# Self-attention's first batch projected by column groups with two transfer queues, and the last weight loads placed ahead of the stack transfers

## The chip, the cores and the metric

One core of a Trainium2 chip runs the whole kernel. The metric is the device time of one execution in microseconds (us), as a median of several runs. The core has a matrix engine (TensorE, PE in the profile), VectorE (DVE), ScalarE (ACT), GpSimd (POOL) and SyncE (SP). Each runs its own list of instructions in the order in which it is written, and waits for the others at semaphores. A transfer (DMA) is issued from an engine's queue and carried out by 16 shared DMA engines.

## What is computed

A decoder layer on 16 batches of 224 tokens with 512 features: self-attention (16 heads of 32, rotary positions, causal mask), cross-attention on a context of 750 rows per batch, and a feed-forward with ternary weights, each on a layernorm of its input and added to it.

```python
x = x + _L0_attn_ref(_layernorm(x, axis=-1), L0_attn_w_qkv, L0_attn_w_out)
x = x + _L0_xattn_ref(_layernorm(x, axis=-1), ctx_1024, L0_xattn_Wq, L0_xattn_Wk, L0_xattn_Wv)
x = x + _L0_ffn_ref(_layernorm(x, axis=-1), L0_ffn_w_gate, L0_ffn_w_up, L0_ffn_w_down)
```

## The kernel before

Three stages follow each other: `self_attention`, `cross_attention`, `feed_forward`, each ended by a barrier of all engines. Products are made in split precision: a value is written as a high part (a cast on ScalarE, names with `hi`) and a low part (VectorE's subtraction, names with `lo`), and a product is three passes of matmuls, hi by hi, low by hi, hi by low.

Self-attention runs a software pipeline over the batches. `whole_run` calls `body(b)` on every engine for b from -1 to 16; `body(b)` does the attention of batch b in four groups of four heads (the index s or c), the q, k and v projections of batch b+1, the output projection of batch b-1 and the layernorm of batch b+2. Every engine has its own `body`, written out by hand in the order in which that engine runs it; there is no scheduler.

For one batch the steps are these. VectorE takes the row statistics, GpSimd the reciprocal standard deviation (L43 to L280), and y is turned by TensorE (L630). `project_qk(b, c, n)` makes q (n=0) and k (n=1) of head group c with 12 matmuls each (L623) into `work`. `rope` multiplies on VectorE (L506, L507) and GpSimd (L290, L292); `qk_high` on ScalarE (L374) and `qk_low` on GpSimd (L307) split the result into `parts`. SP's `stack` (L208) then copies `parts` to `stacked` in 16 transfers of 112 KB for each pair of groups, so that one matmul does all products of the split. `half_scores` (L693, L694) reads `stacked`; VectorE masks and takes the maximum (L517), ScalarE the exponentials (L384, L387), GpSimd normalises (L300, L301), TensorE turns the probabilities (L707), ScalarE and VectorE copy them out (L395, L527), and `attend` (L717, L720) and `project_out` (L623) end the batch.

Four weight matrices of 1 MB (q, k, v, out) come through the two buffers `w_raw0` and `w_raw1` (L184) and are split by `weights_high` (ACT L350) and `split_weights` (DVE L473), each as one instruction of 128x2048. Later `w_raw` also takes a 768 KB piece of the feed-forward's weights per batch, of which ScalarE sums the magnitudes (L409), counted by `w_abs_ready`. At the end `w_raw` takes the cross-attention's `w_q` (L250) and `w_k` (L258), of which `fold_query_key` (PE L661) makes one folded matrix in the last batch, b = 15.

The lines of SP's `body` that order the last loads are these:

```python
                if ahead and before:
                    stack(b + 1, 0)
                if static and b == B - 2:
                    sp.wait_ge(w_abs_ready, B - 1)
                    sp.dma_start(w_raw[0][:], w_q.rearrange("(c p) n -> p c n", p=128)).then_inc(next_w_loaded, 16)
```

In `cross_attention` TensorE sums w_total (L1512), projects the query (L1425), then makes the scores (L1425), whose operand `qt` VectorE splits in two halves (L1318).

## Time and profile before

| | us |
|---|---|
| median of 3 runs | 1412.84 (1411.8 to 1413.33) |
| the profiled execution's own time | 1415.94 |
| its span, first to last instruction | 1414.1 |
| PE busy in it | 1362.1 (96%) |
| DVE, ACT, POOL busy | 1017.6 (72%), 815.0 (58%), 498.5 (35%) |
| mean granted clock of TensorE | 0.989 |

Self-attention takes about the first 611 us, cross-attention reaches to about 1060 us, and the rest is the feed-forward. In rows of the timeline the columns are: start in us, duration in us, engine, line, operation, what is written <- what is read, shapes, count, and in brackets the idle time of the engine before it with what ended it. SPq is SP's transfer queue; its duration is the time taken for issuing.

### The profile page before, as it was taken

To read this page: it belongs to the slowest core of one execution; us is meant where nothing else is said; L and a number is where in the kernel's file an instruction comes from. 1 tells how busy PE (TensorE), PEld (TensorE's weight loads), DVE (VectorE), ACT (ScalarE), POOL (GpSimd) and SP (SyncE) were. 2 spreads that over 40 slices of the span, in tenths; PEclk is the share of its full clock that TensorE was granted. 3 is DMA by queue.
4 is the path that set the end of the run, shared out by engine and by line. 5 is a ranking of instruction groups with operands and counts; after the bars stand their busy time and mean duration, and the time that the engine had idled before them with its cause. 6 is when DMAs were issued, how large, how long until landed. Compare 5 with 4: busy or idle time off the path is not lost. (4 is left out here: it accounts for less than half of the span.)

```text
span 1414.1 us, 30115 instructions
## 1 busy us (share of the span) xinstructions
PE 1362.1 (96%) x9786; PEld 1080.8 (76%) x9786; DVE 1017.6 (72%) x2975; ACT 815.0 (58%) x2100; POOL 498.5 (35%) x802
## 2 busy tenths in 40 slices
PE   5899999999999998989999999999998999999998
PEld 5788888888888886579999999999996444444443
DVE  4566666667666666458677776777765988888886
ACT  2577777776777766544344434444342666676765
POOL 3677777777777776201000000000000111111110
PEclk9799999999999999999999999999999999999999
DMA  6666666666666668457655666556555211122221
GB/s 195 168 168 174 170 176 173 174 166 165 165 165 171 172 172 223 152 175 211 206 176 181 197 215 198 170 181 202 198 181 164 98 67 67 67 69 73 80 67 45
DMA packets 110379, 220.44 MB, mean 156 GB/s; under 512 B 12832, under 2 KB 44048, under 8 KB 110320
## 3 DMA queue, kind: packets, MB, share of 16 engines
q1 hardware_dynamic: 110320, 219.70, 53.7%
q8 instruction: 32, 0.52, 0.2%
q14 instruction: 27, 0.22, 0.0%
HBM read 132.61 MB, written 28.31 MB: 114 GB/s over the span
## 5 line engine op out<-in xcount | busy, mean ns | idle before, releaser
L384 ACT ACTIVATE sa_probs<-sa_scores,sa_neg_max 112x224 f32<-112x224 f32 x256 | 116.5, 455 | 65.0 <-DVE sa_neg_max L517 65.0
L517 DVE CUSTOM_DVE_ANT_0 sa_scores<-sa_scores,sa_mask 112x224 f32<-112x224 f32 (+1 forms) x512 | 151.7, 367 | 0.1
L300 POOL TENSOR_TENSOR sa_probs<-sa_probs,sa_rsums 112x896 f32<-112x896 f32 x64 | 107.7, 1682 | 101.5 <-DVE sa_rsums L523 101.5
L43 POOL TENSOR_TENSOR rs_tmp<-mean_var,newton 112x2 f32<-112x2 f32 x32 | 6.3, 198 | 378.2 <-DVE mean_var L1297 372.8
L527 DVE COPY sa_probs_t<-sa_turned 112x336 f32<-112x336 f32 x128 | 64.3, 502 | 96.9 <-PE sa_turned L707 96.9
L43 POOL TENSOR_TENSOR tile_tmp<-tile_mean_var,tile_newton 128x1 f32<-128x1 f32 x28 | 5.4, 192 | 301.8 <-DVE tile_mean_var L1748 250.7
L1425 PE MATMUL ca_bank<-ca_pt_hi,ca_ctx_hi 125*128 125x224 f32 x384 | 105.3, 274 | 2.2 <-DVE ca_pt_lo L1343 2.2
L1425 PE MATMUL ca_bank<-ca_pt_lo,ca_ctx_hi 125*128 125x224 f32 x384 | 105.2, 274 | 0.0
L1425 PE MATMUL ca_bank<-ca_pt_hi,ca_ctx_lo 125*128 125x224 f32 x384 | 105.2, 274 | 0.0
L1926 PE MATMUL ff_down_psum<-ff_down_w,ff_h_t 128*128 128x512 bf16 x448 | 101.3, 379 | 0.3 <-ACT ff_h_t L1714 0.3
L707 PE MATMUL sa_turned<-identity,sa_probs 112*112 112x112 f32 x768 | 96.4, 262 | 5.1 <-POOL sa_probs L301 4.7
L707 PEld LDWEIGHTS sa_turned<-identity,sa_probs 112*112 112x112 f32 x768 | 81.2, 135 | 18.9 <-POOL sa_probs L301 5.1
L387 ACT ACTIVATE sa_probs<-sa_scores,sa_neg_max 112x112 f32<-112x112 f32 x256 | 92.8, 363 | 0.0
L290 POOL TENSOR_TENSOR sa_swapped<-sa_swapped,sa_sin 128x448 f32<-128x448 f32 x64 | 73.6, 1150 | 53.4 <-DVE sa_swapped L507 53.4
L1425 PE MATMUL ca_bank<-ca_ctx_t_hi,ca_qt_hi 128*112 128x376 f32 (+1 forms) x256 | 85.3, 333 | 1.3 <-DVE ca_qt_lo L1318 1.3
L1425 PE MATMUL ca_bank<-ca_ctx_t_lo,ca_qt_hi 128*112 128x376 f32 (+1 forms) x256 | 85.5, 334 | 0.0
L1425 PE MATMUL ca_bank<-ca_ctx_t_hi,ca_qt_lo 128*112 128x376 f32 (+1 forms) x256 | 85.5, 334 | 0.0
L1926 PEld LDWEIGHTS ff_down_psum<-ff_down_w,ff_h_t 128*128 128x128 bf16 x448 | 43.7, 98 | 53.1 <-issue 0.5
L1132 ACT CAST ca_ut_hi<-ca_bank 128x448 fp32r<-128x448 f32 x32 | 17.1, 536 | 111.8 <-PE ca_bank L1425 111.8
L395 ACT COPY sa_probs_t<-sa_turned 112x336 f32<-112x336 f32 x128 | 57.8, 452 | 41.2 <-PE sa_turned L707 39.2
L1792 DVE TENSOR_REDUCE ff_h_max<-ff_h 128x1 f32<-128x512 f32 x112 | 76.2, 680 | 1.1
L1425 PEld LDWEIGHTS ca_bank<-ca_pt_hi,ca_ctx_hi 125*128 125x128 f32 x384 | 73.7, 192 | 2.6 <-DVE ca_pt_lo L1343 2.6
(216 smaller groups left out, 4384.6 us busy)
## 6 DMA issues: line engine op xcount, KB each, us to landing
sa_stacked<-sa_parts SPq DMA_DIRECT2D x512, 112.0 KB, 2.3
early<-in_context_t SPq DMA_DIRECT2D x32, 750.0 KB, 7.5
early<-in_context SPq DMA_DIRECT2D x32, 750.0 KB
x<-x_out SPq DMA_DIRECT2D x32, 448.0 KB, 4.3
sa_w_raw<-in_w_pieces SPq DMA_DIRECT2D x16, 768.0 KB, 6.5
ca_w_piece<-in_w_pieces SPq DMA_DIRECT2D x16, 768.0 KB, 5.0
x_in<-in_x SPq DMA_DIRECT2D x16, 448.0 KB, 4.1
sa_x_res<-in_x SPq DMA_DIRECT2D x16, 448.0 KB, 4.9
```

Source lines behind the costliest of these rows:

```text
L290: nc.gpsimd.tensor_tensor(swapped[c % 2][:], swapped[c % 2][:], sin[:], ALU.mult).then_inc(rope_product, 1)
L300: nc.gpsimd.tensor_tensor(probs[gp][:, :, 0:2 * T], probs[gp][:, :, 0:2 * T], late, ALU.mult)
L384: nc.scalar.activation(probs[gp][:, h, 0:2 * T], scores[0:T, h, 0:2 * T], ACT.Exp, scale=-1.0, bias=neg_max[gp][:, G + h:G + h + 1], accum ...
L387: last = nc.scalar.activation(probs[gp][:, h, 2 * T:3 * T], scores[0:T, h, 2 * T:3 * T], ACT.Exp, scale=-1.0, bias=neg_max[gp][:, h:h + 1] ...
L395: nc.scalar.copy(probs_t[gp][:, h, :], turned[0][0:T, 0:3 * T]).then_inc(turned_act, 1)
L517: last = nc.vector.tensor_tensor_reduce(block, block, rows, -1.0, -MASKED, ALU.add, ALU.min, neg_max[gp][:, n:n + 1])
L527: nc.vector.tensor_copy(probs_t[gp][:, h, :], turned[1][0:T, 0:3 * T]).then_inc(turned_dve, 1)
L707: last = nc.tensor.transpose(turned[h % 2][0:T, n * T:(n + 1) * T], probs[gp][:, h, at:at + T], identity[0:T, 0:T])
L1132: nc.scalar.copy(target[:, 2 * n:2 * n + 2, :], bank[source[n]][:, 0:2 * S].rearrange("p (c q) -> p c q", c=2)).then_inc(ready, 1)
L1425: last = mm(out, left(i, c), right(j, c), start=(c == 0 and k == 0), stop=(c == chunks - 1 and k == 2))
L1792: nc.vector.tensor_reduce(h_max[:, c:c + 1], h[p][:, c * 512:(c + 1) * 512], AX_X, ALU.max, apply_absolute_value=True).then_inc(max_ready, 1)
L1926: last = mm(down_psum[:], h_t[:, k, :], down_w[:, k, :], start=(k == 0), stop=(k == FC - 1))
```

## The change

**First batch.** The q and k weights are laid out by column group c on the host, as `w_qk[n, :, c, :]`, and loaded, cast and subtracted in eight pieces of 128x512 (`load_qk_weights`, `qk_weights_high`, `split_qk_weights`), each awaited by its own product in `project_qk`. The v weights get a buffer of their own, `v_raw`, which shares its memory with `stacked1`, and are loaded without a wait. Of the first stack's 16 transfers 8 go through ScalarE's queue (`stack_first`). x comes in two halves. The first layernorm's last steps move from GpSimd to VectorE, TensorE waits for the identity alone, VectorE for the mask only in `body(0)`. The output weights' cast and subtraction move from `body(-1)` to `body(0)`.

**Last batches.** The piece for b = 15 is loaded in SP's `body(13)`, after the x1 store and before `stack(14, 1)`; ScalarE's magnitudes of it move from s = 2 to s = 1 of `body(14)`; `w_q` and `w_k` are loaded in SP's `body(14)` before `stack(15, 0)`. In TensorE's `body(16)` `project_out(15, 0, 0)` and `project_out(15, 1, 0)` each move ahead of the pair of turns that they followed, and the last `project_out` halves start on `at_hi`.

**Cross-attention.** The sum of w_total goes behind the first query projection and to another bank, VectorE's `weight_limits` behind `half_low`, and `scores` starts with half of `qt`.

```diff
+            def load_qk_weights(c):
+                for n in range(2):
+                    sp.dma_start(w_raw[n][:, c, :], w_qk[n, :, c, :]).then_inc(qk_w_in[c], 16)
...
+            load_qk_weights(0)
+            sp.dma_start(identity[:], ident[:, :]).then_inc(ident_in, 16)
+            load_qk_weights(1)
             sp.dma_start(cos[:], rope_cos[:, :]).then_inc(rope_in, 16)
             sp.dma_start(sin[:], rope_sin[:, :]).then_inc(rope_in, 16)
+            load_qk_weights(2)
+            load_qk_weights(3)
+            sp.dma_start(v_raw, w_v.rearrange("(c p) n -> p c n", p=128)).then_inc(w_in[0], 16)
             sp.dma_start(x_in[1][:], tokens(x, 1)).then_inc(x_loaded[1], 16)
-            sp.wait_ge(w_lo_ready, 1)
-            load_weights(2, w_qkv[:, 1024:1536])
-            sp.wait_ge(w_lo_ready, 2)
-            load_weights(3, w_out)
+            sp.dma_start(mask[:], causal[:, :]).then_inc(mask_in, 16)
+            sp.wait_ge(w_lo_ready, 8)
+            sp.dma_start(w_raw[1][:], w_out.rearrange("(c p) n -> p c n", p=128)).then_inc(w_in[1], 16)
...
+            def stack_first():
+                act.wait_ge(qk_lo_ready, 2)
+                for h in range(G // 2, G):
+                    for product in range(4):
+                        q_part, k_part = product % 2, 2 + product // 2
+                        act.dma_start(stacked[0][32 * product:32 * product + 32, h].bitcast(F32),
+                                      parts[0][32 * h:32 * h + 32, q_part:k_part + 1:k_part - q_part].bitcast(F32)
+                                      ).then_inc(stack_loaded[0], 16)
...
+            def split_qk_weights(c):
+                for n in range(2):
+                    dve.wait_ge(w_hi_ready, 2 * c + n + 1)
+                    nc.vector.tensor_tensor(w_lo[n][:, c, :], w_raw[n][:, c, :], w_hi[n][:, c, :].bitcast(F32),
+                                            ALU.subtract).then_inc(w_lo_ready, 1)
...
                 if static and b == -1:
                     turn_y(0)
-                    split_weights(1)
+                    split_qk_weights(1)
                     dve.wait_ge(rope_in, 32)
+                    rope(0, 0)
+                    split_qk_weights(2)
+                    rope(0, 1)
+                    split_qk_weights(3)
+                    split_weights(2)
...
-                if ahead:
+                if ahead and not (static and b == B - 2):
...
+                if static and b == B - 2:
+                    for n, w in enumerate((w_q, w_k)):
+                        sp.wait_ge(w_abs_ready, B - 1 + n)
+                        sp.dma_start(w_raw[n][:], w.rearrange("(c p) n -> p c n", p=128)).then_inc(next_w_loaded, 16)
                 if ahead and before:
                     stack(b + 1, 0)
-                if static and b == B - 2:
-                    sp.wait_ge(w_abs_ready, B - 1)
-                    sp.dma_start(w_raw[0][:], w_q.rearrange("(c p) n -> p c n", p=128)).then_inc(next_w_loaded, 16)
...
+                if static and b == B - 3:
+                    sp.wait_ge(w_abs_ready, b + 1)
+                    sp.dma_start(w_raw[p][:, 0:3, :], w_pieces[bass.ds((b + 2) * 128, 128), :].rearrange(
+                        "p (m n) -> p m n", m=3)).then_inc(piece_loaded[p], 16)
...
+                if static and b == B:
+                    pe.wait_ge(at_lo_ready, 4 * b - 1)
+                    project_out(b - 1, 0, 0)
                 if before:
                     turn_probs(4 * b - 1, 1, 0)
                     turn_probs(4 * b - 1, 1, 1)
...
-                pe.wait_ge(qt_ready, 2 * b + 2)
+                pe.wait_ge(qt_ready, 2 * b + 1)
```

VectorE's list before, from the first projections (`work`) to the first scores: `folded_lo`, `w_early2` and `sa_w_lo` are low parts of weights, `sa_rope_sum` and `sa_swapped` the rope of one head group.

```order
L495 TENSOR_TENSOR yt_lo<-sa_turned1,yt_hi 128x4x112
L473 TENSOR_TENSOR w_early2<-sa_w_raw1,w_early0 128x2048
L506 TENSOR_TENSOR sa_rope_sum0<-sa_work0,sa_cos 128x448
L507 STREAM_SHUFFLE sa_swapped0<-sa_work0 128x448
L506 TENSOR_TENSOR sa_rope_sum1<-sa_work1,sa_cos 128x448
L507 STREAM_SHUFFLE sa_swapped1<-sa_work1 128x448
L480 BN_STATS bn<-x_in1 112x6 x2
```

The same place on VectorE now:

```order
L574 TENSOR_TENSOR sa_rope_sum0<-sa_work0,sa_cos 128x448
L575 STREAM_SHUFFLE sa_swapped0<-sa_work0 128x448
L519 TENSOR_TENSOR folded_lo<-sa_w_raw0,folded_hi 128x512
L519 TENSOR_TENSOR w_early2<-sa_w_raw1,w_early0 128x512
L574 TENSOR_TENSOR sa_rope_sum1<-sa_work1,sa_cos 128x448
L575 STREAM_SHUFFLE sa_swapped1<-sa_work1 128x448
L519 TENSOR_TENSOR folded_lo<-sa_w_raw0,folded_hi 128x512
L519 TENSOR_TENSOR w_early2<-sa_w_raw1,w_early0 128x512
L524 TENSOR_TENSOR sa_w_lo2<-sa_v_raw,w_early1 128x2048
L531 BN_STATS bn<-x_in1 112x6 x2
```

Four of the eight small subtractions and the v weights' large one now stand between and behind the first two ropes; before, no subtraction stood between a rope and the statistics behind them.

SP's queue in `body(14)` before, cut to its first stack rows and its loads:

```order
L243 DMA sa_w_raw1<-in_w_pieces 128x1536
L208 DMA sa_stacked0<-sa_parts0 32x2x448
L208 DMA sa_stacked0<-sa_parts0 32x896
...
L250 DMA sa_w_raw0<-in_w_q 128x4x512
L254 DMA x1<-x_out1 112x2x512
L258 DMA sa_w_raw1<-in_w_k 128x4x512
L208 DMA sa_stacked1<-sa_parts1 32x2x448
```

And SP's queue now, from the end of `body(13)`:

```order
L269 DMA x1<-x_out0 112x2x512
L273 DMA sa_w_raw1<-in_w_pieces 128x1536
L222 DMA sa_stacked1<-sa_parts1 32x2x448
...
L238 DMA sa_x_res0<-in_x 112x2x512
L243 DMA x_in1<-x1 112x2x512
L263 DMA sa_w_raw0<-in_w_q 128x4x512
L263 DMA sa_w_raw1<-in_w_k 128x4x512
L222 DMA sa_stacked0<-sa_parts0 32x2x448
```

The two loads now stand ahead of the 16 transfers to `stacked0`, and the piece for b = 15 ahead of those to `stacked1` of b = 14.

## Rows read from the trace of the kernel before

**Rows 1.** The page: TensorE's busy tenths in 40 slices of the span.

```profile
PE   5899999999999998989999999999998999999998
```

**Rows 2.** Timeline, 0 to 43 us, the first batch.

```profile
4.62 1.29 DVE L480 BATCH_NORM_STATS2 bn<-x_in 112x6 f32<-112x512 f32 x2 [4.62 <-DMA x_in<-in_x]
8.73 1.00 DVE L489 TENSOR_SCALAR y<-x_in,mean_var,rstd 112x512 f32<-112x512 f32 x2 [2.53 <-POOL rstd L280]
10.26 1.75 PE L630 MATMUL sa_turned<-identity,y 112*128 112x112 f32 x8 [10.26 <-DMA sa_mask<-in_causal]
12.63 1.20 PE L623 MATMUL sa_work<-yt_hi,folded_hi 128*128 128x224 f32 x4 [0.62 <-ACT yt_hi L358]
20.39 0.62 DVE L506 TENSOR_TENSOR sa_rope_sum<-sa_work,sa_cos 128x448 f32<-128x448 f32 x1 [2.21 <-PE sa_work L623]
27.95 2.25 POOL L307 TENSOR_TENSOR sa_parts<-sa_rope_sum,sa_parts 128x448 fp32r<-128x448 f32 x2
30.23 10.42 SPq L208 DMA_DIRECT2D sa_stacked<-sa_parts  x16
31.49 0.72 PE L623 MATMUL sa_work<-w_early,yt_hi 128*112 128x512 f32 x2 [1.86 <-DVE sa_swapped L507]
42.36 0.36 PE L693 MATMUL sa_scores<-sa_stacked 128*112 128x224 f32 x1 [1.75 <-DMA sa_stacked<-sa_parts]
```

**Rows 3.** Timeline, 31 to 34 us: a weight subtraction and GpSimd's small steps.

```profile
31.33 2.28 DVE L473 TENSOR_TENSOR sa_w_lo<-sa_w_raw,w_early 128x2048 fp32r<-128x2048 f32 x1
31.50 2.16 POOL L49 TENSOR_TENSOR rs_tmp<-rs_tmp 112x2 f32<-112x2 f32 x1
33.74 0.20 POOL L51 TENSOR_TENSOR rs_tmp<-rs_tmp,newton 112x2 f32<-112x2 f32 x1
```

**Rows 4.** Windows: stretch, its length, busy us of PE, PEld, DVE, ACT, POOL, clock, DMA share, GB/s.

```profile
31.00:40.60 9.60, 8.13 (x32) 5.80 (x32) 2.61 (x2) 5.09 (x7) 8.89 (x13) 0.82 0.72 167
...
12.60:17.00 4.40, 4.16 (x16) 3.64 (x16) 3.56 (x4) 1.90 (x1) 0.00 (x0) 1.00 0.58 148
...
22.40:28.90 6.50, 6.50 (x58) 6.50 (x57) 2.63 (x7) 1.14 (x2) 4.84 (x5) 1.00 0.30 96
42.40:47.10 4.70, 4.70 (x28) 4.70 (x29) 4.59 (x20) 1.82 (x9) 0.00 (x0) 0.64 0.99 280
```

**Rows 5.** Timeline, 44 to 55 us: the first group of batch 0.

```profile
49.14 1.14 POOL L290 TENSOR_TENSOR sa_swapped<-sa_swapped,sa_sin 128x448 f32<-128x448 f32 x1 [7.22 <-DVE sa_swapped L507]
...
54.09 1.37 PE L707 MATMUL sa_turned<-identity,sa_probs 112*112 112x112 f32 x6 [2.91 <-POOL sa_probs L301]
```

**Rows 6.** Timeline, 539 to 556 us: SP's queue and ScalarE in batch 14.

```profile
539.96 0.35 ACT L400 CAST sa_at_hi<-sa_work 128x224 fp32r<-128x224 f32 x1 [0.85 <-PE sa_work L720]
...
543.34 11.05 SPq L208 DMA_DIRECT2D sa_stacked<-sa_parts  x16
...
549.68 0.62 ACT L409 ACTIVATE sa_w_raw<-sa_w_raw 128x512 f32<-128x512 f32 x1
...
555.66 0.46 SPq L258 DMA_DIRECT2D sa_w_raw<-in_w_k  x1
```

**Rows 7.** Timeline, 564 to 573 us: TensorE folds w_q and w_k in batch 15.

```profile
564.87 5.73 PE L661 MATMUL sa_work<-sa_w_raw 128*128 128x512 f32 x8 [6.17 <-DMA sa_w_raw<-in_w_k]
...
571.01 1.90 PE L661 MATMUL sa_work<-sa_w_raw 128*128 128x512 f32 x4
```

**Rows 8.** Timeline, 597 to 621 us: self-attention's end, cross-attention's start.

```profile
597.99 0.38 DVE L531 TENSOR_TENSOR sa_at_lo<-sa_work,sa_at_hi 128x224 fp32r<-128x224 f32 x1
599.21 0.92 PE L707 MATMUL sa_turned<-identity,sa_probs 112*112 112x112 f32 x6 [1.78 <-POOL sa_probs L301]
...
604.88 0.58 PE L717 MATMUL sa_scores<-sa_probs_t,sa_v 112*32 112x224 f32 x8
...
617.46 0.59 DVE L1318 TENSOR_TENSOR ca_qt_lo<-ca_bank,ca_qt_hi 128x448 fp32r<-128x448 f32 x1
...
620.29 0.43 PE L1425 MATMUL ca_bank<-ca_ctx_t_hi,ca_qt_hi 128*112 128x376 f32 x1 [1.28 <-DVE ca_qt_lo L1318]
```

More of the change, by code:

```diff
@@ L204, in stack @@
                 sp.wait_ge(qk_lo_ready, 4 * b + 2 * pair + 2)
-                for h in range(G):
+                if isinstance(b, int) and b == 0 and pair == 1:
+                    sp.wait_ge(w_lo_ready, 9)
+                for h in range(G // 2 if isinstance(b, int) and b == 0 and pair == 0 else G):
                     for product in range(4):
@@ L1379, in body @@
                     turn_y(b + 1)
-                if static and b == -1:
-                    weight_limits()
                 if ahead:
@@ L1509, in body @@
                     turn_y(b + 1)
-                if static and b == -1:
-                    pe.wait_ge(ones_ready, 1)
-                    mm(w_sum[:, 0:3], ones[:], w_total[:], start=True, stop=True).then_inc(w_sum_psum, 1)
                 if static and b == B:
@@ L1520, in body @@
                     project_query(b + 1)
+                if static and b == -1:
+                    pe.wait_ge(ones_ready, 1)
+                    mm(w_sum[:, 0:3], ones[:], w_total[:], start=True, stop=True).then_inc(w_sum_psum, 1)
                 if here:
```

172 lines of the change are left out of this document (103 added, 69 removed).

## The prediction

> **What bounds the kernel now.** I read the page first, for TensorE's busy tenths by slice [rows 1]: 9 nearly everywhere, and a gap only in the first slices and around the end of self-attention. In between every engine works ahead of TensorE, so an earlier start of its steady work, or a shorter stop at the seam, goes through to the end. Then I followed the timeline of the first 43 us [rows 2]: the first scores start at 42.36, after a chain x landed 4.62, y 8.73, turned from 10.26, projected from 12.63, first rope 20.39, low parts of q and k 27.95, 16 stack transfers issued from 30.23 for 10.42 us, the last landing 42.36 - 40.65 = 1.7 us after. Last I read the seam. TensorE stands still for 6.17 us before 564.87 for w_k, issued at 555.66 only because SP had to issue the 11.05 us of stack transfers from 543.34 first [rows 6, 7].
>
> A second thing to see is speed. For 12.60 to 17.00 16 matmuls fill 4.16 us, 0.26 us each, and for 22.40 to 28.90 58 fill 6.50, 0.11 each [rows 4]. The granted clock reads 1.00 in both, so here the rate is taken from the rows. After the idle time before the first scores the granted clock is 0.64 for 42.40 to 47.10 [rows 4], a mix of the 1.2 and 2.4 GHz levels. An idle stretch ahead of work costs about 2 us on top of itself: the first 8 fold matmuls take 5.73 us, where twice 1.90 would be 3.8 [rows 7].
>
> **First batch, step by step.** (a) y: x's first half is counted while the second lands, which saves half of 1.29 us, 0.64 [rows 2]. The reciprocal's four small steps and the scale go from GpSimd (steps of 0.20 us, some 0.28 apart, [rows 3]) to VectorE, for which the trace has no such chain. The saving lies between 0 and 5 x 0.28 = 1.4; I take 0.6, as VectorE's steps have a semaphore between them too. y starts at 8.73 - 1.24 = 7.5 and its first half is done at 8.0.
> (b) TensorE's turn waited for the mask until 10.26 [rows 2], now for the identity alone. When that landed no row shows; between 8.0 and 10.26, and I take 8.1, since it is behind about 1 MB where the mask was behind 1.5 MB. From turn to projection stays 12.63 - 10.26 = 2.4, so the projections start at 10.5.
> (c) Group 0's q and k are 24 matmuls. At the slow rate's start-to-start of 0.21 (12 between 12.63 and about 15.1) they take 5.1, less some 0.5 if the rate rises within. Nothing stops them now: the weights come in quarter matrices. The first rope starts at about 15.1, against 20.39.
> (d) From the first rope to the stack were 30.23 - 20.39 = 9.84 us. Here the new order matters. In [rows 3] a GpSimd step of normally 0.20 us takes 2.16, and ends as VectorE's subtraction of weights (2.28 us, both operands in SBUF) ends: the two exclude each other. The change puts five subtractions among the first ropes, four of 2.28 / 4 = 0.57 and one of 2.28, 4.6 us. GpSimd meanwhile has six operations of 1.14 (rope multiply and add, twice [rows 5], and two low parts, 2.25 [rows 2]), 6.8 us. If all exclude each other the path is VectorE's rope (about 1.3) plus 4.6 plus 6.8 = 12.7, and the stack starts at 27.8; if none does, at 15.1 + 8.6 = 23.7, as the second group's product is no longer late. I take 28.0, on the side of rows 3.
> The Trainium skill, page "SBUF — State Buffer", section "Who interferes with whom", states the rule: a VectorE instruction with two SBUF inputs contends with a GpSimd instruction that reads SBUF, and whoever issues first holds the pair to the end. By that rule the start is 27.8, without it 23.7; the trace agrees in [rows 3], 2.16 against 0.20.
> (e) Two orders then race for the first scores. The stack: 8 transfers from SP and 8 from ScalarE. If each queue issues at SP's 10.42 / 16 = 0.65, issuing ends after 5.2 and the last lands at 28.0 + 5.2 + 1.7 = 34.9. But the DMA engines are already 0.72 busy under one queue [rows 4], so 16 transfers need at least 0.72 x 10.42 = 7.5 us of all of them: 28.0 + 7.5 + 1.7 = 37.2. If the second queue brings nothing: 40.1. I take 37.2.
> The Trainium skill, page "DMA: Bandwidth & Descriptors", section "Issuing engines are not separate DMA queues", says that starting DMAs from several engines only saves the sequencer's time, and this is the reason to prefer the 37.2 to the 34.9; rows 4 bear it out as far as a share of 0.72 goes.
> TensorE: v's projection started 1.3 after the stack's issue, at 31.49, held by the ropes of the second pair [rows 2]. The same ropes hold it now: 29.4. From there to its end and the turn of batch 1's y were 40.61 - 31.49 = 9.1, with a stop of about 1 for the v weights' low part, which is gone. That gives 37.5, and with a little for ScalarE, whose 8 issues stand ahead of batch 1's layernorm, 37.9. TensorE is last, not the stack; first scores at 37.9, **4.5 us earlier** than 42.36. Ends: 34 (no exclusion) and 41.5 (one queue's worth of time, and the identity no earlier).
> (f) Batch 0's first group took 54.09 - 42.36 = 11.7 us to the first turned probabilities [rows 2, 5]. GpSimd's rope of 49.14 is behind VectorE's, behind TensorE's projection, which ran at the slow mix of 0.64 [rows 4] after an idle of 1.75. TensorE now comes to the scores straight out of 8 us of work; 28 matmuls of 4.7 us at a clock of 0.64 are 3.0 at 1.00, 1.7 less. I take **1.6**, ends 0 and 2.5. The output weights' cast and 2.28 us subtraction move into this batch. The cast lies in ScalarE's wait for the next maxima. The subtraction delays maxima for which TensorE has 5 us of projection to do first, and can hold up GpSimd by 2.3 us, so the stack transfers of batch 1. That is nothing if covered, up to 2 if not; I take 0.
> The first batch gives 6.1, ends 1 and 10.5.
>
> **Last batches.** w_k needs the piece for b = 15 summed. That piece is now issued a whole batch group ahead of them, behind the x1 store of batch 12, and its three sums of 0.62 [rows 6] come behind the cast of 539.96, so they end at 539.96 + 0.35 + 1.9 = 542.2. w_k is issued by 542.8, and stack(15, 0) at 543.34 as before, as its data are not ready earlier. On SP nothing but this stack and the x1 store is queued behind the new wait. 1 MB that before came with another MB in 9.2 us is there by about 550, and the fold can start at 564.87 - 6.17 = 558.7. It saves the 6.17 and, without idle before it, 5.73 - 3.7 = 2.0: **8.1 us** [rows 7]. Ends 4 and 8.5. ScalarE's 1.9 us of sums hide in TensorE's projections.
> Batch 16: `project_out` (six matmuls of 512 columns) starts when 597.99 + 0.38 is done, at 598.4, where TensorE waited until 599.21 for probabilities [rows 8]. The product runs in the wait and not at the slow rate behind it, so the last attend comes at about 603.0 instead of 604.88, 1.9. Starting the last products on the hi part saves at most what the low part takes, 0.38. The idle of 1.0 us before 598.4 may still slow the clock; ends 0 and 2.3, I take **2.0**.
> Cross-attention: scores waited 1.28 for the second half of qt [rows 8]. Now they may start when half of it is there, which 617.46 + 0.59 makes, and do half a product, six matmuls or 1.0 us, ahead; the w_total matmul's removal ahead of the projection gives 0.4 that mostly vanishes in the same wait. I take **1.2**, ends 0 and 1.6. `weight_limits` on VectorE stands behind, beside 8 us of scores.
>
> Sum: 6.1 + 8.1 + 2.0 + 1.2 = 17.4 us. Against the profiled execution's own 1415.94 that is 1398.5; that execution is 3.1 us over the median of the runs, and the terms are stretches of waiting that every run has, so I take them off the median: 1412.84 - 17.4 = **1395.4**.
>
> **Rivals.** (A) The forecast, within 4 us, 0.58. (B) GpSimd and VectorE do not hold each other up among the splits: stack at 23.7, scores at 34, 3.9 us more, 1391. For it: only one instance in the trace; against: that one is exact to 0.05 us. 0.15. (C) The first batch gives about 1: the ScalarE queue is slow at issuing (no row shows it issuing), batch 1's layernorm stands behind it, and the stack is no sooner than one queue makes it, 1400.5. 0.14. (D) The seam gives half: the scores that need stack(15, 0) stand about 1.0 us ahead of 558.7, so it has only 557.7 - (543.34 + 11.05 + 1.7) = 1.6 us to spare, and w_k now travels beside it. 3 us late costs 1.4 of waiting and 2 of slow clock, and a late w_k the same, about 1400. 0.06. (E) Nothing to measure, within 0.2%: the first batch's gain is given back by batch 1's stack and D comes too. 0.04. (F) Slower: SP waits for `w_abs_ready` 16 with stack(15, 0) behind it. If the sums of b = 15 came late because their piece landed late, every us past 544.9 is a us of TensorE's stop. It decides against the change only once it has eaten 17.4, past 562: 1416 or more. The margin of 2.7 us and the piece's 10 us lead speak against it. 0.03.
>
> **The numbers.** Likeliest 1395.4. The range must take in A, C and most of B: 1390 to 1401.5. A measurement of this kernel can tell 0.2%, 2.8 us, from no change: faster 0.93, same 0.04, slower 0.03.
>
> **What would show it.** First scores near 38 and the first stack issue near 28; GpSimd rows of 1.14 stretched to 1.7 or 3 while a subtraction of weights runs; stack issue from two queues some 7 us long; no wait for w_k, fold from 558.7 - 6 = 552.6 on this shorter time line; the last attend 4.6 us behind the low part that was at 597.99, where it was 6.5. It is wrong if the stack issues at 24 or 30, if the fold waits for anything, or if the distance from the first scores to the fold changes by more than 3 us beside the terms above.

## The result, and the profile after

The kernel after takes 1401.80 us (1398.79 to 1405.41, 4 runs) against 1413.09 of the kernel before on the same chip: 11.3 us less, ratio 0.9926, interval 0.9905 to 0.9946. Forecast were 1395.4, and 1401.5 as the upper end. The sign was right, the size was not: 17.4 us were forecast and 11.3 came. The profiled execution of after took 1405.41 us, its span is 1403.6, 10.5 less than that of before. Two further comparisons of the same kernel gave 1400.03 and 1401.56.

The page's row for TensorE, answering to [rows 1]: the dip at self-attention's end is shallower, the one at the start is as it was.

```profile
PE   5899999999999999989999999999998999999998
```

The timeline of the first batch, answering to [rows 2]. L519 is the subtraction of a quarter matrix, L524 of a whole one, L333 the low parts of q and k; ACTq is ScalarE's transfer queue.

```profile
7.49 1.00 DVE L557 TENSOR_SCALAR y<-x_in,mean_var,rstd 112x512 f32<-112x512 f32 x2
8.19 1.73 PE L701 MATMUL sa_turned<-identity,y 112*128 112x112 f32 x8 [8.19 <-DVE y L557]
10.54 1.20 PE L694 MATMUL sa_work<-yt_hi,folded_hi 128*128 128x224 f32 x4 [0.62 <-ACT yt_hi L398]
16.11 0.62 DVE L574 TENSOR_TENSOR sa_rope_sum<-sa_work,sa_cos 128x448 f32<-128x448 f32 x1 [3.78 <-PE sa_work L694]
17.22 0.67 DVE L519 TENSOR_TENSOR folded_lo<-sa_w_raw,folded_hi 128x512 fp32r<-128x512 f32 x1
17.81 1.65 DVE L519 TENSOR_TENSOR w_early<-sa_w_raw,w_early 128x512 fp32r<-128x512 f32 x1
22.64 3.24 DVE L524 TENSOR_TENSOR sa_w_lo<-sa_v_raw,w_early 128x2048 fp32r<-128x2048 f32 x1
22.74 0.39 SPq L209 DMA_DIRECT2D sa_w_raw<-in_w_out  x1
23.68 4.26 POOL L333 TENSOR_TENSOR sa_parts<-sa_rope_sum,sa_parts 128x448 fp32r<-128x448 f32 x2
27.98 5.28 SPq L222 DMA_DIRECT2D sa_stacked<-sa_parts  x8
27.98 5.58 ACTq L390 DMA_DIRECT2D sa_stacked<-sa_parts  x8
29.57 1.20 PE L694 MATMUL sa_work<-w_early,yt_hi 128*112 128x512 f32 x2 [5.38 <-DVE sa_swapped L575]
40.48 0.53 PE L770 MATMUL sa_scores<-sa_stacked 128*112 128x224 f32 x1 [2.65 <-DMA sa_stacked<-sa_parts]
```

Down to v's projection at 29.57 (forecast 29.4) the steps hold within 0.2 us, but for the first rope, 16.11 for 15.1. TensorE is done with the turn of batch 1's y at 40.48 - 2.65 = 37.83, where 37.9 was forecast. But it cannot go on: the stack, forecast at 37.2, has landed only at 40.48.

Windows of the same trace, answering to [rows 4] (length, busy us of PE, PEld, DVE, ACT, POOL, clock, DMA share, GB/s): TensorE waiting and starting again, and the 4.7 us behind the first scores.

```profile
27.00:33.00 6.00, 3.43 (x8) 2.60 (x9) 2.48 (x9) 0.00 (x0) 5.30 (x12) 0.50 0.95 244
40.50:45.20 4.70, 4.70 (x23) 4.70 (x24) 2.49 (x18) 2.80 (x15) 0.00 (x0) 0.50 0.79 187
```

The clock behind the first scores is 0.50, not the 1.00 on which 1.6 us of the forecast rested; 0.64 was before. The first turned probabilities, answering to [rows 5], come 53.60 - 40.48 = 13.1 us after the first scores, before 11.7, forecast 10.1. The output weights' subtraction looks like a third loss: it stands beside GpSimd's low parts and makes them 4.29 us long instead of 2.24 (e6 below tests it).

```profile
53.60 1.30 PE L784 MATMUL sa_turned<-identity,sa_probs 112*112 112x112 f32 x6 [2.92 <-POOL sa_probs L327]
...
59.50 2.67 DVE L524 TENSOR_TENSOR sa_w_lo<-sa_w_raw,sa_w_hi 128x2048 fp32r<-128x2048 f32 x1
59.98 4.29 POOL L333 TENSOR_TENSOR sa_parts<-sa_rope_sum,sa_parts 128x448 fp32r<-128x448 f32 x2
```

Batch 1's first scores come at 78.59, in the profile of before at 78.79: of 6.1 us 0.2 were left.

The seam, answering to [rows 6] and [rows 7]: SP's queue, and the fold.

```profile
537.62 0.46 SPq L263 DMA_DIRECT2D sa_w_raw<-in_w_q  x1
...
541.96 0.39 SPq L263 DMA_DIRECT2D sa_w_raw<-in_w_k  x1
543.13 11.04 SPq L222 DMA_DIRECT2D sa_stacked<-sa_parts  x16
...
558.23 3.65 PE L733 MATMUL sa_work<-sa_w_raw 128*128 128x512 f32 x8
562.30 1.90 PE L733 MATMUL sa_work<-sa_w_raw 128*128 128x512 f32 x4
```

There is no bracket: TensorE waits for nothing, and the eight take 3.65 us instead of 5.73. Next, self-attention's end with cross-attention's start, answering to [rows 8].

```profile
589.27 0.38 DVE L599 TENSOR_TENSOR sa_at_lo<-sa_work,sa_at_hi 128x224 fp32r<-128x224 f32 x1
589.71 0.71 PE L694 MATMUL sa_work<-sa_w_hi,sa_at_hi 128*112 128x512 f32 x2 [0.99 <-DVE sa_at_lo L599]
...
594.60 0.59 PE L794 MATMUL sa_scores<-sa_probs_t,sa_v 112*32 112x224 f32 x8 [0.69 <-DVE sa_probs_t L595]
...
606.74 1.12 DVE L1395 TENSOR_TENSOR ca_qt_lo<-ca_bank,ca_qt_hi 128x448 fp32r<-128x448 f32 x2
607.39 0.43 PE L1501 MATMUL ca_bank<-ca_ctx_t_hi,ca_qt_hi 128*112 128x376 f32 x1 [1.14 <-DVE ca_qt_lo L1395]
```

VectorE makes both halves of `ca_qt_lo` one right behind the other, from 606.74, since a subtraction of 128x1500 for the context (L1337, 604.95 for 1.72 us) stands ahead of them. Cross-attention's scores start at 607.39 instead of 620.29, 12.9 us sooner, and the span ends 10.5 sooner. The other 2.4 lie in parts with the same code: first scores of cross-attention to the feed-forward's first matmul 469.9 against 469.1, from there to the end 326.3 against 324.7. In all executions of this study, with whatever edits, the latter lies between 323.7 and 328.4.

Between these two ends little varies. In 16 of the 20 traces of this study TensorE takes 478.4 to 478.9 us from batch 1's first scores to those of b = 15, so a gain or loss up to batch 1's first scores goes through whole to the last batch. The other four, e7, e11, e15 and e18, take 479.5 to 479.8.

### The profile page after: what moved, and what is told of

Its sections match the earlier page's. It is cut to its first block and busy times, and to the rows that moved or that the text cites. A ratio compares the mean times of both kernels' runs of the same rounds, so it can differ in the third digit from the quotient of the medians.

```text
span 1403.6 us, 30098 instructions
## 1 busy us (share of the span) xinstructions
PE 1356.7 (97%) x9746; PEld 1080.3 (77%) x9786; DVE 1021.3 (73%) x2985; ACT 815.0 (58%) x2106; POOL 499.3 (36%) x795
## 5 line engine op out<-in xcount | busy, mean ns | idle before, releaser
L333 POOL TENSOR_TENSOR sa_parts<-sa_rope_sum,sa_parts 128x448 fp32r<-128x448 f32 x64 | 76.2, 1213 | 0.8 <-ACT sa_parts L414 0.8
L318 POOL TENSOR_TENSOR sa_rope_sum<-sa_swapped,sa_rope_sum 128x448 f32<-128x448 f32 x64 | 74.2, 1160 | 5.0
```

What stands on the lines that cost most here:

```text
L318: nc.gpsimd.tensor_tensor(rope_sum[c % 2][:], swapped[c % 2][:], rope_sum[c % 2][:], ALU.add).then_inc(qk_ready, 1)
L333: nc.gpsimd.tensor_tensor(parts[c // 2][:, 1:4:2, c % 2, :], rope_sum[c % 2][:].rearrange("p (n s) -> p n s", n=2), parts[c // 2][:, 0:4:2 ...
```

## The experiments

First each half by itself.

**e1**, the first batch's change alone:

```diff
-                    for n, w in enumerate((w_q, w_k)):
-                        sp.wait_ge(w_abs_ready, B - 1 + n)
...
+                    sp.wait_ge(w_abs_ready, B - 1)
+                    sp.dma_start(w_raw[0][:], w_q.rearrange("(c p) n -> p c n", p=128)).then_inc(next_w_loaded, 16)
...
-                pe.wait_ge(qt_ready, 2 * b + 1)
+                pe.wait_ge(qt_ready, 2 * b + 2)
```

> The kernel after with the edits of the last batches, of batch 16's tail and of cross-attention undone, so the first batch's change alone. My theory from the trace after: the first scores come at 40.5 instead of 42.36, and what is gained (1.9 us) is spent again by batch 0 (first group 1.4 us longer, output weights' subtraction), so that the start of group 3 is 0.2 us earlier and the whole 0 to 1 us faster than before: 1412 to 1413. The prediction's term was 6.1 us: 1407. The rival: the difference of the two traces at group 3 is that of one execution only, and the gain is 3 us or more.

Measured: 1415.14 us against 1412.95, in the medians 2.2 **slower**. The ratio is 1.0011, with an interval of 1.0000 to 1.0021 from 12 and 17 runs, so it may also be no change; the forecast 6.1 us are ruled out.

**e2**, the other half: the kernel before with the new seam, batch 16 and cross-attention:

```diff
+                    for n, w in enumerate((w_q, w_k)):
+                        sp.wait_ge(w_abs_ready, B - 1 + n)
...
+                if static and b == B:
+                    pe.wait_ge(at_lo_ready, 4 * b - 1)
+                    project_out(b - 1, 0, 0)
...
-                pe.wait_ge(qt_ready, 2 * b + 2)
+                pe.wait_ge(qt_ready, 2 * b + 1)
```

> The kernel before with the edits of the last batches, batch 16's tail and cross-attention, and the first batch as before. My theory: this carries nearly all of the gain, the three terms 8.1 + 2.0 + 1.2 = 11.3 us, less what cross-attention gives back (in the traces scores of cross-attention start 12.9 us earlier, the end comes 10.5 us earlier): 10 to 11.5 us faster than before, 1401.5 to 1403. Fold with no wait for w_k, last attend about 4.6 to 5.0 us behind the low part. Rival (first batch matters too, as predicted): 11.3 and the kernel after is 1 to 3 us faster still.

Measured: 1399.49 us, 13.5 less (0.9903, 0.9889 to 0.9918); twice more, as **e12** and **e16**, 1399.96 and 1400.91, 12.2 and 12.0 less. This half is the whole gain, and more than the 10 to 11.5 us of the theory.

**e8**, of that half only the loads:

```diff
+                    for n, w in enumerate((w_q, w_k)):
+                        sp.wait_ge(w_abs_ready, B - 1 + n)
...
                 if ahead and before:
                     stack(b + 1, 0)
```

> The kernel before with only the loads of the last batches moved (piece for b = 15, w_q and w_k ahead of the stack, magnitudes at s = 1): no new tail in batch 16, cross-attention as before. The prediction's term is 8.1: 1404.9. The kernel with all three edits measured 13.5 us less than before, so the tail and cross-attention would be worth 5.4, more than the 3.2 predicted. Theory 1: the loads alone give 9 to 10 (one wait of 6.2 and a slow clock on both sides of it), 1403 to 1404. Rival: the loads give 8 or less and the tail is worth over 5.

Measured: 1401.37 us, 11.5 less (0.9917, 0.9904 to 0.9929). From b = 15's first scores to its last the trace has 24.7 us instead of 33.1, the 8.4 for which 8.1 was forecast. The rest is behind it: from there to cross-attention's scores 26.3 us instead of 29.5, though this code was not touched and TensorE waits there for the same things (1.78, 0.89, 1.97 and 1.28 us). What differs is the granted clock; why it stays up there, no run shows. Windows in batch 16 and at cross-attention's first projection, first of the kernel before, then of e8:

```profile
600.00:603.00 3.00, 3.00 (x10) 2.17 (x10) 0.51 (x1) 0.19 (x1) 0.00 (x0) 0.50 0.00 0
612.00:615.00 3.00, 3.00 (x22) 3.00 (x22) 2.88 (x7) 2.02 (x2) 0.00 (x0) 0.73 0.74 234
```

```profile
586.60:589.60 3.00, 3.00 (x19) 2.30 (x17) 1.02 (x2) 0.63 (x2) 0.00 (x0) 1.00 0.11 42
598.60:601.60 3.00, 3.00 (x30) 3.00 (x29) 2.97 (x4) 0.98 (x2) 0.00 (x0) 1.00 0.61 139
```

In all three executions with the old loads (before, e1, and e13 below) that stretch is 29.5 us. With the edits of batch 16 and cross-attention added to the new loads it is 25.3 or 25.4 in every execution, the clock 1.00 in it: they give 1.0 by themselves, where 2.0 and 1.2 were forecast. All of it lies behind the last attend. That comes 4.95 us after the end of the low part in the kernel after and 4.92 in e8, where `project_out` stands at its old place: once the clock stays up, moving the product ahead brings nothing there.

The next question was why the first batch gives nothing. There were three suspects from the trace of after: the piece of 768 KB beside the stack, the second queue, the output weights' subtraction.

**e3**, the piece behind the first stack's landing:

```diff
+                    if static and b == -1:
+                        sp.wait_ge(stack_loaded[0], 256)
```

> The kernel after, but the 768 KB piece of the feed-forward's weights that SP issues at 33.3, right behind its 8 stack transfers, waits until the first stack has landed. My theory: the piece shares the DMA engines with the stack and is why the stack landed at 40.45 instead of the predicted 37.2. Then the stack lands at about 37.5, TensorE goes from the turn of y (ends 37.8) to the first scores at 38.0 with no wait, batch 0's scores do not start at the slow clock, and the first scores come 2.5 us earlier than after; at group 3 of batch 0 1 to 3 us of that are left. Rival: the stack's own 16 transfers need until 40.4 on 16 DMA engines however little runs beside them; then first scores at 40.4, nothing changes.

Measured: 1398.65 us (0.9897, 0.9882 to 0.9911), but not by that mechanism. The stack landed 12.05 us after its issue, not 9.5. Windows of e3:

```profile
34.00:36.00 2.00, 2.00 (x9) 1.49 (x8) 0.00 (x0) 1.60 (x4) 1.25 (x2) 0.87 1.06 217
36.00:38.00 2.00, 1.86 (x13) 1.38 (x11) 0.00 (x0) 0.87 (x2) 1.48 (x2) 1.00 0.21 48
```

From 37.0 to 38.5 the DMA share is 0.05 to 0.06, about one of the 16 DMA engines at work with the last of the packets. The first scores came at 39.03 because the stack was issued at 26.98, 1.0 us sooner than in the kernel after (its first rope came at 15.11), and TensorE waited only 1.16 us; the clock stayed at 1.00, and the first group took 6.26 us instead of 9.28. As the kernel after without this edit has such executions too (e9 and e14 below), it is not shown that the piece's move is worth anything.

**e4**, one queue:

```diff
-                for h in range(G // 2 if isinstance(b, int) and b == 0 and pair == 0 else G):
+                for h in range(G):
...
-                    if static and b == -1 and s == 1:
-                        stack_first()
```

> The kernel after with all 16 transfers of the first stack on SP's queue, as before. Issue 27.98 + 10.4 = 38.4, last landing at 40.1. My theory: since the piece for the feed-forward is then issued only behind the stack, its competition is gone, and the stack lands at 40.1, the same as with two queues (40.45); time as after within 1 us. Rival (the prediction's bound from 0.65 us per issue): the second queue is worth 2.9 us or more, first scores at 43 and the kernel slower than after by 2 to 3 us.

Measured: 1401.66 us (0.9921, 0.9908 to 0.9934), landing 12.1 us after the issue. Against this one trace of the kernel after the second queue is worth nothing; e9, e14 and e11 below, with 10.4 to 10.8 us, show that it can be worth 1.3 to 1.7. The Trainium skill ("DMA: Bandwidth & Descriptors", "Issuing engines are not separate DMA queues") says that a second issuing engine only saves the sequencer's time; the traces agree as far as this: 5.6 us of issue instead of 10.4, and a landing after 12.5 us instead of 12.1 in this pair.

**e5**, the v weights' subtraction behind the ropes of groups 2 and 3:

```diff
                     split_qk_weights(3)
-                    split_weights(2)
...
                         rope(b + 1, s + 1)
+                    if static and b == -1 and s == 2:
+                        split_weights(2)
```

> The kernel after, with VectorE's 2048-column subtraction of the v weights moved back behind the ropes of groups 2 and 3. My theory: it and GpSimd's two low parts of q and k exclude each other (4.26 us instead of 2.25 in the trace after), so without it GpSimd's low parts take 2.25 again, the stack issues at about 26.0 instead of 27.98, lands 12.3 us later at 38.3, first scores 38.3 and 1 to 3 us less in all. Rival: the low parts are late for another reason, stack issue stays within 0.5 us of 27.98 and v's projection only gains a wait of 1 us.

Measured: 1404.67 us (0.9936, 0.9922 to 0.9950). The first half of the theory holds: the low parts take 2.23 us again, the stack issues at 25.63. Its other half falls:

```profile
25.63 5.51 SPq L222 DMA_DIRECT2D sa_stacked<-sa_parts  x8
25.64 5.85 ACTq L390 DMA_DIRECT2D sa_stacked<-sa_parts  x8
31.18 0.58 SPq L257 DMA_DIRECT2D sa_w_raw<-in_w_pieces  x1
...
41.58 0.53 PE L771 MATMUL sa_scores<-sa_stacked 128*112 128x224 f32 x1 [5.37 <-DMA sa_stacked<-sa_parts]
```

```profile
24.00:30.00 6.00, 2.98 (x6) 1.81 (x7) 4.46 (x7) 0.02 (x1) 5.45 (x10) 0.63 1.00 303
30.00:36.00 6.00, 6.00 (x27) 4.55 (x25) 0.00 (x0) 3.32 (x6) 5.76 (x7) 0.80 1.07 221
36.00:41.60 5.60, 0.23 (x4) 0.02 (x1) 1.16 (x2) 1.06 (x3) 1.30 (x2) 0.78 0.99 259
```

The DMA engines are full from the output weights' start to the landing. The sooner issue only moves the stack closer to the 1 MB and the x of batch 2 that SP issued at 22.4 and 22.9, and it lands 16 us later.

**e6**, the output weights' cast and subtraction back at the end of `body(-1)`:

```diff
-                    if static and b == 0 and s == 1:
+                    if static and b == -1 and s == 3:
                         split_weights(3)
```

> The kernel after, with the cast and the subtraction of the output weights back at the end of body(-1). My theory: from the first scores to batch 0's group 4 (the first scores of batch 1) the kernel after takes 38.1 us and the kernel before 36.2 to 36.4; the subtraction inside batch 0 stretches a GpSimd low part from 2.24 to 4.29 and so makes stack(1, 0) 2 us late. With it back: 36.3 us, and the whole 1.5 to 2 us faster than after. Rival: at its old place it delays batch 0's first maxima (43.3 instead of 42) and the whole stays as after.

Measured: 1405.58 us (0.9942, 0.9929 to 0.9955), batch 0 takes 37.9 us: no gain. GpSimd's low parts take 2.24 us again, but from the second group's scores to batch 1's TensorE takes 28.8 us in both kernels. My theory fell, the rival's conclusion held.

**e7**, 24 matmuls ahead of the first scores:

```diff
+                if static and b == 0:
+                    for n in range(24):
+                        mm(scores[0:T, 0, 0:2 * T], w_hi[2][:, n % KC, 0:T], w_lo[2][:, n % KC, 0:2 * T],
+                           start=True, stop=True, skip_group_check=True)
                 if here:
                     half_scores(b, 0, 0)
```

> The kernel after, with 24 matmuls of 224 columns on the v weights ahead of batch 0's first scores, whose product the scores overwrite. They do nothing but fill TensorE's wait for the stack (2.65 us in the trace after). My theory: the wait costs twice, since the granted clock after it is 0.50 for 6 us and the first group takes 9.28 us from first scores to the second group's, against 6.26 where the wait is under 1.2 us. With the filler the first scores come at 40.5 as after, the first group takes 6.3, and the whole is 2 to 3 us faster. Rival: the group's 9.3 us have another limit (maxima, exponentials, GpSimd), and the time stays.

Measured: the first scores at 40.16 and the second group's 6.17 us later, so batch 1's first scores at 75.11 instead of 78.5: the slow clock is what made the group 9 us long. The median, 1403.10 (0.9932, 0.9919 to 0.9944), does not show the 3 us beside the 0.9926 of the kernel after, which was timed on another chip; as a gain in time this stays inconclusive.

By then, three traces of the old first batch (e2, e8, before) disagreed by 4.7 us, so the next question was how far one trace is to be trusted. **e9** and **e14** are the kernel after again, **e13** the kernel before.

> The kernel after, unchanged, a second time, beside the others of this call. The trace of the kernel before showed the first scores at 42.36, but two executions with that same first batch, and only the seam changed, showed them at 39.91 and 37.70, for the stack's issue at 27.8 and 25.6 instead of 30.2. My theory: the first batch of the kernel before varies by several us between executions, and its profiled one was a late one, so that the gain I read from it was partly not there. This run should show first scores near 40.5 to 41 again (four executions with the new first batch gave 40.2 to 40.9) and 1401 to 1404 in the median. Rival: the new first batch varies as much, and a second profile shows 38 or 43.

> The kernel before, unchanged, one more profile. If the profiled execution that the prediction rests on was a late one (theory 1): the first stack issues at 25.5 to 28.3, first scores at 37.7 to 40.4, batch 1's first scores at 74.2 to 77.0, where the prediction's profile has 30.23, 42.36 and 78.79. If not (theory 2): 30 and 42 again.

> The kernel after, unchanged, one more profile. Three executions with this first batch issued the stack at 27.9 to 28.0; it landed at 40.48, 40.91 and 38.33, and batch 1's first scores came at 78.6, 78.4 and 73.0. Theory 2 (it usually loses): 40.5 and 78.5 again. Theory 1 alone: 38.3 and 73.

The medians: 1400.03 us for e9 (0.9925, 0.9902 to 0.9948). For e12, the old first batch with the other half, I had expected 1 to 3 us less than for the kernel after on the same chip. It took 1399.96, so its rival, within 0.5 us, held. e13 bears out theory 1, and e9 and e14 came sooner than I expected. e13 and e14 are single runs, of 1409.24 and 1397.28 us. Measured, all executions of the two first batches as they stand, in us:

| old first batch | stack issued | first scores | wait before | first group | batch 1's first scores |
|---|---|---|---|---|---|
| before (of the prediction) | 30.23 | 42.36 | 1.75 | 7.89 | 78.79 |
| e12 | 28.23 | 40.35 | 1.50 | 7.89 | 77.02 |
| e2 | 27.76 | 39.91 | 0.28 | 6.26 | 76.10 |
| e16 | 27.53 | 39.67 | 0.32 | 6.28 | 75.81 |
| e8 | 25.58 | 37.70 | 1.64 | 7.89 | 74.24 |
| e13 | 25.39 | 37.50 | 1.47 | 6.26 | 71.83 |
| **new first batch** | | | | | |
| after | 27.98 | 40.48 | 2.65 | 9.28 | 78.59 |
| e17 | 27.81 | 41.00 | 3.45 | 8.85 | 78.45 |
| e1 | 27.96 | 40.91 | 3.26 | 8.91 | 78.44 |
| e14 | 27.12 | 37.96 | none | 6.32 | 73.12 |
| e9 | 27.86 | 38.33 | 0.24 | 6.27 | 73.00 |

The means of the last column are 75.6 and 76.3. The profile on which I priced the change is the latest of six. In it the first 1 MB of weights was there at 9.68, in e13 at 7.54: ScalarE's first cast in e13,

```profile
7.54 1.90 ACT L350 CAST folded_hi<-sa_w_raw 128x2048 fp32r<-128x2048 f32 x1 [5.51 <-DMA sa_w_raw<-in_w_qkv]
...
25.39 10.42 SPq L208 DMA_DIRECT2D sa_stacked<-sa_parts  x16
...
37.50 0.36 PE L693 MATMUL sa_scores<-sa_stacked 128*112 128x224 f32 x1 [1.47 <-DMA sa_stacked<-sa_parts]
```

and the new first batch has two outcomes. In e9 the first scores come nearly as forecast, though the stack, forecast at 37.2, is still last, by 0.24 us:

```profile
27.86 5.33 SPq L222 DMA_DIRECT2D sa_stacked<-sa_parts  x8
27.86 5.62 ACTq L390 DMA_DIRECT2D sa_stacked<-sa_parts  x8
33.23 0.58 SPq L257 DMA_DIRECT2D sa_w_raw<-in_w_pieces  x1
38.33 0.36 PE L770 MATMUL sa_scores<-sa_stacked 128*112 128x224 f32 x1 [0.24 <-DMA sa_stacked<-sa_parts]
```

with the stack landing 10.5 us after its issue; in the three late ones it takes 12.5 to 13.2, TensorE waits 2.7 to 3.5 us, and the clock takes as much again. The median from issue to landing of the output weights sorts them too: 5.8 and 5.7 us in e9 and e14, 7.5 to 7.8 in the others; why the same load is slower in some executions, no run shows. So the loads ahead of the stack were the next suspect.

**e11**: the piece waits as in e3, and the output weights are loaded behind both stacks, cast and subtracted one group later. **e10** is the same with e5's move.

```diff
-            sp.wait_ge(w_lo_ready, 8)
-            sp.dma_start(w_raw[1][:], w_out.rearrange("(c p) n -> p c n", p=128)).then_inc(w_in[1], 16)
...
                 if ahead:
                     stack(b + 1, 1)
+                if static and b == -1:
+                    sp.wait_ge(w_lo_ready, 8)
+                    sp.dma_start(w_raw[1][:], w_out.rearrange("(c p) n -> p c n", p=128)).then_inc(w_in[1], 16)
```

> The same without the move of the v weights' subtraction, so the stack issues at 27 to 28 as in the kernel after, with neither the output weights nor the piece beside it. My theory (bytes): it lands 9 to 10.5 us after its issue instead of 12.5, first scores at 37.9, the time at which TensorE is done and which the prediction named; 2 to 4 us faster than after. Rival (12 us in any case): first scores at 39.5 to 40, 0 to 2 us faster.

> The kernel after with three moves: the v weights' subtraction behind the ropes of groups 2 and 3, the 768 KB piece behind the landing of the first stack, and the 1 MB load of the output weights behind both stacks (its cast and subtraction one group later). In the kernel with the first move alone the stack issued 2.3 us sooner but landed 16 us after its issue, as 4.05 MB of output weights, x, stack and piece kept the DMA engines full from 24.4 to 41.6. My theory (bytes): 1.83 MB alone at the 220 GB/s of that stretch are 8.3 us, so issued at 25.6 the stack lands at 36, the first scores come at 36.3 when TensorE has turned y, no slow clock, and the kernel is 4 to 6 us faster than after. Rival (the stack needs 12 us in any case, as in three kernels): 37.7.

Measured: with nothing beside it the stack lands 10.4 us after its issue in e11 (first scores 38.27) and at most 10.3 in e10, where they start at 35.52 and TensorE, not the stack, is last. In e11:

```profile
27.85 5.29 SPq L220 DMA_DIRECT2D sa_stacked<-sa_parts  x8
...
38.27 0.36 PE L773 MATMUL sa_scores<-sa_stacked 128*112 128x224 f32 x1 [0.33 <-DMA sa_stacked<-sa_parts]
```

In time this brought nothing, 1401.85 and 1401.81 (0.9929 and 0.9936): batch 1's first scores come 11.7 us after group 3's instead of 9.2, since now the output weights' one subtraction holds VectorE and GpSimd there. In e10:

```profile
62.25 4.21 DVE L527 TENSOR_TENSOR sa_w_lo<-sa_w_raw,sa_w_hi 128x2048 fp32r<-128x2048 f32 x1
...
64.40 3.07 POOL L321 TENSOR_TENSOR sa_rope_sum<-sa_swapped,sa_rope_sum 128x448 f32<-128x448 f32 x1
```

**e15**: e10 with this subtraction in four of 512 columns, behind the reciprocals and at the end of groups 2 and 3:

```diff
+            def split_out_quarter(k):
+                last = nc.vector.tensor_tensor(w_lo[3][:, k, :], w_raw[1][:, k, :], w_hi[3][:, k, :].bitcast(F32),
+                                               ALU.subtract)
```

> The kernel with the v weights' subtraction behind the ropes and the piece and the output weights' load behind the first stack, and the output weights' subtraction in four instructions of 512 columns, one at a time behind the reciprocals and at the end of groups 2 and 3 of batch 0. Where the one of 2048 stood, the trace has it 4.21 us long beside GpSimd, and batch 1's first scores come 11.74 us after group 3's instead of 9.19. My theory: with quarters that is 9.2 to 9.8, batch 1's first scores at 71.0, and the median 2 us less than with the whole (1401.8): 1399 to 1400, so at most 1 us ahead of the kernel with the old first batch. Rival: the loss comes from piece(1) or the stack transfers of batch 1, and stays.

> The kernel before with only the new seam, tail and cross-attention, beside e15 on the same chip. 1399.5 and 1400.0 in two other runs; the same within 1 us is expected. If the best first batch is worth anything, e15 is faster than this by over 1 us.

Measured: 1397.96 us (0.9899, 0.9877 to 0.9921) against e16's 1400.91 on the same chip. First scores at 36.67 with no wait, batch 1's at 72.14, group 3 to batch 1 in 9.45 us. The four take 0.64 to 1.66 us:

```profile
61.27 1.25 DVE L532 TENSOR_TENSOR sa_w_lo<-sa_w_raw,sa_w_hi 128x512 fp32r<-128x512 f32 x1
61.93 2.13 POOL L329 TENSOR_TENSOR sa_probs<-sa_probs,sa_rsums 112x896 f32<-112x896 f32 x1
63.84 1.66 DVE L532 TENSOR_TENSOR sa_w_lo<-sa_w_raw,sa_w_hi 128x512 fp32r<-128x512 f32 x1
...
73.72 1.30 DVE L532 TENSOR_TENSOR sa_w_lo<-sa_w_raw,sa_w_hi 128x512 fp32r<-128x512 f32 x1
```

The last of the four reaches into batch 1's first group, which takes 9.2 us here and in e18 and 8.2 in the kernel after: TensorE waits 0.69 us in it for VectorE's copy of the turned probabilities. So about 1 us of the earlier start is given back there; that the quarter is the cause is likely from its place, and not tested.

Last, that kernel and the kernel after on one chip:

> The kernel after, unchanged, beside e18 on the same chip. Median 1399 to 1402 and a wide spread (1398 to 1406 in two earlier comparisons), since some executions have the late stack and the slow clock behind it (78.5 for batch 1's first scores) and some not (73.1).

> The kernel of e15 again. If taking the loads away from the first stack is worth something, 1397 to 1399.5, and a narrower spread than e17's: under 3 us from its fastest to its slowest. Rival: the two medians agree within 1 us.

Measured: 1401.56 (1397.57 to 1405.39) and 1399.25 us (1397.43 to 1401.89), ratios 0.9918 (0.9896 to 0.9940) and 0.9902 (0.9883 to 0.9922). The new order is 2.3 us better in the median and 4.5 us wide instead of 7.8, more than the 3 I expected; the fastest runs are equal. The intervals overlap, so this is likely rather than shown.

The traces show why it is so hard to see. Batch 1's first scores come at 71.19 in e18's trace and at 78.45 in e17's, 7.3 us sooner, but the whole execution took 1400.84 and 1402.22 us. 1.4 us are lost up to b = 15, and 4.5 behind cross-attention's first scores, in code that is the same. From there to the end the three traces with the old first batch and all of the other half (e2, e12, e16) take 793.0 to 793.7 us, the thirteen with a new first batch 793.5 to 798.0. No run shows whether a new first batch causes this or what else does, so how much of an earlier batch 1 reaches the end is open.

## Why the prediction was half right

**The seam's loads** (forecast 8.1): 8.4 between b = 15's first and last scores; w_k issued at 541.96 (542.8 forecast), fold without a wait and in 3.65 us. The term was mis-sized in what the loads set off: another 3.2 us behind it, because the clock no longer falls in batch 16 and in cross-attention's first projection. I had counted the slow clock of [rows 7] only where the wait stood.

**Batch 16 and cross-attention** (forecast 2.0 and 1.2): 1.0 together in the traces above. Two steps failed. "The product runs in the wait and not at the slow rate behind it" was to bring 1.9 us: the last attend comes 594.60 - 589.65 = 4.95 us after the low part's end, for 6.5 before and 4.6 forecast, but e8 has 4.92 without the move, so the price was the slow clock behind 598.4, which the loads had already taken away. And the scores "may start when half of it is there, which 617.46 + 0.59 makes": in the kernel after VectorE makes that half only at 606.74, right ahead of the other, so TensorE still waits 1.14 us of the 1.28. All three terms together were forecast at 11.3 and gave 12.0 to 13.5 in the medians.

**The first batch** (forecast 6.1, ends 1 and 10.5) failed: in the medians it costs 2.2 us (e1, where the interval reaches no change), or nothing (1400.03 for the kernel after beside 1399.96 for the old first batch on one chip). Two steps of it failed.

The first is the sentence that the terms "are stretches of waiting that every run has, so I take them off the median". The steps (a) to (e) were worked out against the profiled execution, 3.1 us over the median, and the excess was in the very stretch that was to be improved: its batch 1's first scores, 78.79, are 3.2 us over the mean of six. Against that one execution e9 and e14 gain 5.8 and 5.7 us, as forecast; against the mean of six they gain 2.6.

The second is the stack's landing in (e): "at least 0.72 x 10.42 = 7.5 us of all of them: 28.0 + 7.5 + 1.7 = 37.2". It counts the stack's own bytes and nothing else, and even these too low: with nothing beside it the stack lands after 10.3 to 10.4 us (e10, e11), where 7.5 + 1.7 = 9.2 was forecast. The new order puts the output weights at 22.7 instead of 15.6 to 18.2, 5 us ahead of the stack instead of 10 to 12, and with it x and the piece. Three of five landings came 12.5 to 13.2 us after the issue, two after 10.5 and at most 10.8, with the same loads ahead. That the loads can delay the stack is shown by e5 (16 us) and by their removal in e10 and e11; the piece's own part is not (e3). "TensorE is last, not the stack" therefore failed by 2.7 to 3.5 us in three of five executions and by 0.24 in e9; only in e14 was it so. In the three late ones step (f), which assumed a clock of 1.00 behind the first scores, failed with it: 13.1 us to the first turned probabilities where 10.1 was forecast. In e9 it is 48.46 - 38.33 = 10.1.

Step (d) held: VectorE's subtractions and GpSimd held each other up, which stretched the low parts to 4.26 us and put the stack at 27.98 (forecast 28.0); e5, without it, 25.63, against the 23.7 of rival B, which also dropped the small ones. By the Trainium skill ("SBUF — State Buffer", "Who interferes with whom") whoever issues first holds the pair; the traces agree for 2048 columns and for 512, which take 1.65 us beside GpSimd and 0.67 alone. I saw this and priced it right, but against the profiled 30.23: the old order, without it, issues at 27.45 in the mean of six, the new one at 27.75 in the mean of five. So the new order's lead, 1.3 us at y, 1.4 at the turn and 2.2 at the first rope in the same means, is paid back in full before the stack.

Step (f)'s zero for the output weights in batch 0 held: the trace shows GpSimd held up by 2 us, but taking this out (e6) left TensorE's 28.8 us behind the first group as they were.

Of the signs named in advance, the stack's issue near 28 and the fold without a wait came. The distance from the first scores to the fold, 517.75 us, is 3.0 more than 522.51 - 6.17 - 1.6 = 514.7, just at the 3 us that were to count against the forecast; it is step (f)'s slow clock.

**Rivals.** C was nearest in time (1400.5) and partly in mechanism: the stack is no sooner than with one queue in three of five executions, though not because ScalarE issues slowly (5.58 us for 8). D did not come: the scores waited 0.27 us for stack(15, 0). F did not come. With the first batch at zero the prediction's own sum is 1412.84 - 11.3 = 1401.5, close to the 1401.80 measured. That closeness is in part luck: the late terms gave more than 11.3, and the first batch nothing or a loss. The range's upper end stood there because C had 0.14, and no case had the first batch at a loss.

## What to carry to other kernels

Before a stretch at the start of a kernel is priced from a trace, ask where that execution's excess over the median lies: 3 us over the median is the size of the whole term here, and the start-up, whose loads land at other times in each execution, is the first place to look. Count for a transfer all bytes that are under way when it is issued, and put small transfers for which an engine waits ahead of megabytes that nobody needs yet. Here a long wait cost twice, at its place and in the slow clock behind it (2.65 us and 3.0 in the first group), so a removed wait can pay in a part that was not edited, and a part can be paid only once.

## What the runs showed of the hardware that I had not expected

- The same program's first batch differs by up to 7 us from one execution to the next (78.79 and 71.83), and the page shows it only by one tenth in TensorE's first slice and two tenths of the granted clock in its second.
- TensorE waits of 1.78, 0.89 and 1.97 us at the end of self-attention are followed by a clock of 0.50 and 0.73 where a wait of 6.2 us ended some 35 us earlier, and by 1.00 where it did not.
- In e3 the DMA share fell from 1.12 just before 36 us to 0.06, about one engine of 16, from 37.0 to 38.5, so the stack's last transfer landed 12.05 us after the issue though most of its bytes had moved at 217 GB/s before.
- A 128x2048 subtraction of VectorE, 2.28 us alone, took 3.24, 2.67 or 4.21 us beside GpSimd, and GpSimd's instructions beside it up to 3.07 of 1.14.
